# Convolution attention and scan: the first image loaded in quarters, with five padding products ahead

## What was changed

The load of the first image is four DMAs of a quarter of the tokens each, with a semaphore for each: quarters 0 and 2 are issued by ScalarE, 1 and 3 by SyncE behind the identity matrix. Each of the four transpose jobs waits for its own quarter. The padding products ahead of them are five in place of seven. Nothing else differs.

```diff
-        x_halves, x_loaded = [sem("x_halves0"), sem("x_halves1")], sem("x_loaded")
+        x_parts, x_loaded = [sem(f"x_parts{u}") for u in range(XT_JOBS[0])], sem("x_loaded")
...
+        def first_part(u):
+            n = NJ // XT_JOBS[0] * C
+            return by_token[:, 0, n * u:n * u + n], x_v[0][:, n * u:n * u + n]
...
         @block.sync
         def _(sp):
-            half = slice(NJ // 2 * C, NJ * C)
             sp.dma_start(ident, ins["constants"][:, 0:P]).then_inc(norm_in, 16)
-            sp.dma_start(by_token[:, 0, half], x_v[0][:, half]).then_inc(x_halves[1], 16)
+            for u in (1, 3):
+                sp.dma_start(*first_part(u)).then_inc(x_parts[u], 16)
...
             pe.wait_ge(blank_zeroed, 1)
-            keep_busy(7, pt_ps)
+            keep_busy(5, pt_ps)
             pe.wait_ge(norm_in, 16)
             for u in range(XT_JOBS[0]):
-                pe.wait_ge(x_halves[2 * u // XT_JOBS[0]], 16)
+                pe.wait_ge(x_parts[u], 16)
                 run_job(("XT", 0, u))
...
-            half = slice(0, NJ // 2 * C)
-            act.dma_start(by_token[:, 0, half], x_v[0][:, half]).then_inc(x_halves[0], 16)
+            for u in (0, 2):
+                act.dma_start(*first_part(u)).then_inc(x_parts[u], 16)
             act.wait_ge(blank_zeroed, 1)
             nc.scalar.activation(first_exp[:, :], blank[:, 0:1], ACT.Exp)
```

## The program it belongs to

```python
def _gn(v, G=32, eps=1e-05):
    B_, H_, W_, C_ = v.shape
    g = v.reshape(B_, H_, W_, G, C_ // G)
    m = jnp.mean(g, axis=(1, 2, 4), keepdims=True)
    s = jnp.var(g, axis=(1, 2, 4), keepdims=True)
    return ((g - m) / jnp.sqrt(s + eps)).reshape(v.shape)

x = x + attention_3x3(_gn(x), Wq, bq, Wk, bk, Wv, bv, Wo, bo)   # 8 heads of 32, each token on its 3x3 neighbours
x = x + scans(_gn(x), A, Bv, Cv, Dv, res_scale)                 # h = h @ A + Bv*x; y = Cv*h + (Dv+res)*x, on columns, rows, two diagonals
```

## Baseline

| what | value |
|---|---|
| time before, median of three (lowest to highest) | 110.26 us (110.18 to 110.5) |
| the profiled execution, its own time | 110.28 us |
| its span, on core 7, the slowest | 108.5 us |
| busy in the span: TensorE, VectorE, ScalarE, GpSimd | 101.0, 70.9, 62.1, 43.7 us |
| mean DMA rate, core 7; peak in its first 10 us | 59 GB/s; 350 GB/s |

### Profiler output for the unedited kernel

The page is one execution under the profiler, slowest core; times in us unless marked ns, Lnnn a source line. Parts: engine busy times, 40 slices in busy tenths (PEclk is TensorE's granted clock), DMA queues, the critical chain, the costliest instruction groups (busy, mean ns, idle before and its releaser), DMA issues.

```text
span 108.5 us, 4019 instructions; the slowest of 8 cores (107.4 to 108.5 us)
## 1 busy us (share of the span) xinstructions
PE 101.0 (93%) x1629; PEld 82.3 (76%) x1629; DVE 70.9 (65%) x183; ACT 62.1 (57%) x129; POOL 43.7 (40%) x60
## 2 busy tenths in 40 slices
PE   6999999999999979999999999899988999999950
PEld 6998776788788868777887888486967789769740
DVE  0463944736779578775846758787656686989930
ACT  5062389578663735778486668937343482971410
POOL 8932095913040638312213057630413026486600
PEclk9999999999999999999999999999999999999995
DMA  2641401523520034000341144212110000000125
GB/s 70 162 118 14 143 0 49 146 61 78 144 68 9 2 84 132 6 6 0 93 125 38 22 105 127 60 45 64 51 48 0 9 3 0 0 3 0 45 109 142
DMA packets 11042, 6.45 MB, mean 59 GB/s; under 512 B 2372, under 2 KB 10791, under 8 KB 11024
## 3 DMA queue, kind: packets, MB, share of 16 engines
q1 hardware_dynamic: 10064, 5.71, 19.3%
q10 hardware_dynamic: 960, 0.49, 1.8%
HBM read 1.36 MB, written 0.79 MB: 20 GB/s over the span
## 4 chain that ended last, share of the span: by engine, by line
PE 77%; ACT 5%; SPq 4%; DVE 4%; issue 3%; DMA 2%; POOL 1%; ACTq 0%; DVEq 0%; POOLq 0%
PE v_ps L528 8%; PE op_ps L552 7%; PE qt_ps L515 7%; PE score_ps L505 7%; PE scan_ps L656 6%; PE job_ps L598 5%; PE pt_ps L539 5%; PE op_ps L576 5%; SPq L470 4%; PE pt_ps L711 4%; PE score_ps L656 4%; DMA v_sb<-v_tok 2%; PE qt_ps L562 2%; PE scan_ps L598 2%; PE qt_ps L656 2%
## 5 line engine op out<-in xcount | busy, mean ns | idle before, releaser
L1259 POOL TENSOR_TENSOR probs<-probs,mx 128x480 f32<-128x480 f32 (+1 forms) x17 | 16.0, 944 | 46.7 <-DVE mx L1027 46.7
L1014 DVE TENSOR_TENSOR probs<-score_ps,fixed_in 128x480 f32<-128x480 f32 (+1 forms) x17 | 10.6, 622 | 7.9 <-PE score_ps L505 7.9
L845 ACT ACTIVATE v_tok<-v_ps 120x512 f32<-120x512 f32 (+1 forms) x12 | 7.2, 599 | 9.6 <-PE v_ps L528 8.7
L528 PE MATMUL v_ps<-weights,xw 99*120 99x256 f32 (+1 forms) x48 | 12.6, 385 | 0.0
L836 ACT ACTIVATE q_sb<-qt_ps 128x256 f32<-128x256 f32 x16 | 6.2, 385 | 9.9 <-PE qt_ps L515 9.7
L515 PE MATMUL qt_ps<-xp,weights 99*128 99x128 f32 x64 | 11.0, 294 | 0.0
L1027 DVE TENSOR_REDUCE mx<-probs 128x8 f32<-128x480 f32 (+1 forms) x17 | 10.6, 622 | 0.5
L831 ACT ACTIVATE probs<-probs 128x480 f32<-128x480 f32 (+1 forms) x17 | 9.8, 577 | 1.8 <-POOL probs L1259 1.8
L505 PE MATMUL score_ps<-k_bd,q_sb 64*32 64x120 f32 x512 | 10.4, 270 | 0.1
L552 PE MATMUL op_ps<-v_sb,pt_sb 128*32 128x66 f32 x480 | 10.1, 223 | 0.2 <-DVE x L1047 0.2
L552 PEld LDWEIGHTS op_ps<-v_sb,pt_sb 128*32 128x32 f32 x480 | 7.7, 108 | 3.4 <-issue 3.3
(11 more groups left out here) (151 smaller groups left out, 203.1 us busy)
## 6 DMA issues: line engine op xcount, KB each, us to landing
v_sb<-v_tok SPq DMA_DIRECT2D x24, 123.8 KB, 2.7
v_sb<-v_tok SPq DMA_DIRECT2D x8, 82.5 KB
out<-by_token SPq DMA_DIRECT2D x3, 192.0 KB, 2.0
by_token<-in_x SPq DMA_DIRECT2D x1, 384.0 KB, 3.3
v_sb<-v_tok SPq DMA_DIRECT2D x8, 41.2 KB
weights<-in_weights SPq DMA_DIRECT2D x1, 198.0 KB
by_token<-in_x ACTq DMA_DIRECT2D x1, 192.0 KB, 3.1
by_token<-in_x SPq DMA_DIRECT2D x1, 192.0 KB, 3.5
```

What stands on the lines that cost most here:

```text
L528: done = nc.tensor.matmul(dst, xw[:, g % 2, 2 * pair + t, 0:KC * (r1 - r0)], wv.rearrange("c (j e d) -> c e j d", e=2, d=depth), start=Tru ...
L1014: nc.vector.tensor_tensor(by_bank(probs[:, s % 2, heads_of(g), 0:NK], g), scores_of(g), by_bank(mask[:, heads_of(g)], g), ALU.add)\
L1259: nc.gpsimd.tensor_tensor(scores, scores, mx[:, s % 2, heads_of(g)].unsqueeze(2).broadcast_to(list(scores.shape)), ALU.subtract)\
```

## A guess before measuring

The prediction took the opening chain of padding, transposes and statistics as the bound where the change acts. An earlier start, partly lost to the last quarter, summed to -0.4 us: 110.26 to 109.85 us, range 109.2 to 110.7 us.

## Measured

New time over old: 1.0252, so slower.

The changed kernel takes 113.04 us (median of four, 112.62 to 113.34) against 110.28 us before (median of four, 110.18 to 110.5), a ratio of 1.0252 (95% interval 1.023 to 1.0273). The profiled execution took 112.62 us. The ratios leave out executions far above the fastest of their kernel and the medians keep them, so where only some executions have a core at a lower pace, the median says more, and where one execution is left no ratio is given.

The account below looks back on a forecast made before the run.

Parts of the forecast that it names:

- the landing of the last quarter: First image's load: last quarter lands near 4.7 us and a little later; its statistics pass need only begin by 5.6 us.
- the sum: Whole kernel, over the slowest cores: the earlier start passes to the end as -0.4 us, from 110.26 to 109.85 us.
- a rival only: TensorE's pace: a gap keeps a core at the lower pace, end near 110.8 us; 0.21 for any slowdown over 0.3%.
- between the shorter padding and the first quarter: Place of the TensorE gap that could keep a core at the lower pace through padding and group products, near 110.8 us.
- stays at the higher pace over its 0.66 us gap: Core 3 before the change, waiting for its late half: keeps the higher pace, so losing the pace was held less likely.
- The transposes started sooner: TensorE behind the shorter padding: transposes start some 0.6 us sooner, though not all of it arrives.
- such a gain passes to the end: From first key product to end: cores reaching it 0.7 to 0.85 us sooner have spans 0.8 to 1.1 us shorter.

## Looking back

### Why the prediction was wrong

**The main cause.** TensorE stayed at, or fell back to, the lower of its two paces on six of eight cores, because the change takes padding away ahead of the first data and lets TensorE stand empty in front of late quarters, before it has risen or soon after. Four runs show it. A "late core" here is one whose span reached 109.5 us: none of 208 in the kernel before, 24 of 32 in the changed one, which took 113.04 us.

- With the quarters kept and only the two padding products put back, the fourth quarter is nearly as late as in the changed kernel, and the time is 110.48 us, with 1 late core in 80.
- With the old loads of two halves and only the padding cut to five products, the median is 112.42 us, with 4 late cores in 32. The shorter padding alone is thus enough to catch one or two cores in three of four executions, and the slowest core is the time.
- With the same halves and five products, and a needless wait of 0.61 us or more ahead of the fourth transposes, the time is 113.21 us, with 26 late cores in 32. The loads are those of the kernel before; only the wait was added, and the one core of its trace that kept the higher pace has a span of 108.1 us, so the wait costs little by itself.
- With the changed kernel and two more products in front of the fourth quarter, which fill the wait, the median is 111.84 us, with 9 late cores in 80.

What happens shows on core 4, before and after, in us from the start of the span:

| core 4 | before | after | later by |
|---|---|---|---|
| first transposes | 4.20 | 3.35 | -0.85 |
| fourth transposes | 5.75 | 5.60 | -0.15 |
| group products | 6.80 | 6.91 | 0.11 |
| twelve padding passes | 7.60 | 8.19 | 0.59 |
| first key product | 9.43 | 10.91 | 1.48 |
| first scores | 11.27 | 13.80 | 2.53 |
| span | 108.0 | 110.5 | 2.5 |

All that comes before the group products costs 0.11 us. The rest goes with the pace: the group products take 1.05 us in place of 0.66; the twelve padding passes 2.93 us in place of 1.60; the key products 0.89 us a pair in place of 0.58. About 1.0 us of the delay lies in the key and query products alone (from 1.48 to 2.53). Behind the scores nothing is made up.

The Trainium skill, page "TensorE: Matmul & The Clock Gate", section "Part 1: The HAM clock gate", says that "the default state is throttled, and activity releases the throttle". The traces agree: every kernel here begins at the lower pace (ten passes of padding in 2.50 us, where twelve take 1.60 us later on).

**The first step that failed: the landing of the last quarter.** I took it as "near 4.7 us, and a little later", with a need only by 5.6 us. Its transposes started at 5.49 to 6.25 us. The bytes were not the matter: on SyncE's queue most packets of the two quarters were through by 3.9 us, and 21 to 84 of 256 came after 4.4 us, behind a pause in which hardly any moved. In the kernel before two cores show the same pause, with the second half (18 and 27 of 128 packets); in the changed kernel's trace, with four DMAs, it strikes all eight. With each half split into two DMAs whose rows keep 1,536 bytes, the data are late as well (113.62 us). The Trainium skill, page "DMA: Bandwidth & Descriptors", section "Why a DMA increments its semaphore by 16 and not by 1", says that a DMA is spread over up to 16 engines that finish independently, and is complete with the last of them. The trace agrees: on core 4 the fourth quarter's semaphore had six of its sixteen counts by 4.22 us and the other ten from 5.33 to 5.56 us. Six 768-byte packets there took 1.40 to 1.70 us, where 0.036 us is the median; they ended at 4.89 to 4.97 us, and the last of the 62 late packets at 5.17 us. What makes the pause wasn't settled.

**The second: the sum held nothing for the pace.** The late quarter by itself costs little (110.48 us with seven products); what the sum lacked is what it does to TensorE's pace. I had it as a rival only, right in kind and wrong in place, size and chance (0.21 for any slower time). I named a gap "between the shorter padding and the first quarter" as the way to lose the pace, and priced it at 110.8 us. The first quarter was on time: transposes start at 3.35 us on seven cores and 3.44 us on one, right behind the padding. The longest wait was in front of the fourth quarter on seven cores, of the second on core 5. The price left out that key and query products run at the lower pace too, and that one caught core of eight sets the time: with halves and five products only 4 cores in 32 were late, and yet three of four executions took 112.2 to 112.6 us.

**Why I held it unlikely.** I argued that core 3 of the kernel before "stays at the higher pace over its 0.66 us gap", a wait for its second half. It does, but it had risen before the gap: its first two transposes took 0.51 us, not 0.63. That is no evidence for a core that hasn't risen yet. With seven products and the quarters, the cores still at the lower pace worked from 1.05 to 5.7 us before they came to the wait for the fourth; with five most of them only to 4.8 us. With the old halves and the fourth transposes held back by a needless wait, seven products left 7 late cores in 32, and five left 26.

**What held, and how little it was worth.** The transposes started sooner, by 0.85 us where I said 0.6. The two cores that kept the pace, 0 and 3, have their first key product 0.22 and 0.42 us sooner than before; the last statistics pass waits for the late quarter (its start 6.06 us on core 0, 6.16 before). I also said that such a gain passes to the end. On core 0 it did (span 107.9 us, 108.3 before), on core 3 it did not (108.1, 108.0 before). With the old halves and five products the gain is there on five cores of the trace (first key product at 8.44 to 9.03 us, spans 107.2 to 107.7 us), but the best execution of that kernel still took 110.21 us, since its slowest core was at 108.4 us.

**What stays open.** Why one core rises over the same wait of 0.76 us in which another doesn't: cores 0 and 4 of one execution have the same rows, within 0.01 us, up to 5.60 us. Where TensorE waits little, its pace rises somewhere between 4 and 7.3 us in these traces, at a different time on each core; which cores are caught by a wait looks like chance. The runs show how often, not on what it hangs.

### What to carry to other kernels

Padding products ahead of the first data are a reserve against late data, not waste: before cutting them, look in the timeline at whether each core has reached the higher pace before its first wait, and at all cores, as one in eight sets the time. Read the pace from a product of fixed size (here two passes in 0.38 to 0.42 us or 0.63 to 0.66 us). Splitting a load into more DMAs brings the first part forward and can push the last one back; if TensorE then stands in front of the last part, fill that wait too, which here took the late cores from 24 in 32 to 9 in 80.

### What the hardware showed that I had not expected

- A wait of 0.61 us at 5.1 us was followed by more than 6 us at the lower pace: core 4 of the kernel with two halves, five products and the needless wait still ran its query products, at 12.40 us, in 1.06 us where 0.61 us is the higher pace.
- Two cores of the changed kernel rose and fell again: core 5, whose column of the granted clock reads 0.50 from 8 to 10 us, and core 7. Core 7, after waits of 0.46 and 0.63 us, was at 1.00 until 8 us and at 0.50 (1.2 GHz) from 9 to 11 us, in the midst of unbroken padding products.
- The column of the granted clock reads 1.00 on cores whose products run at the lower pace from the start; it shows 0.50 only where the trace holds an earlier change.
- SyncE's queue pauses at about 3.6 to 4.8 us, with single 768-byte packets of 1.40 to 1.70 us on core 4 beside a median of 0.036 us.
